# Values stored already spread, routing counted by matrix products, and expert numbers read ahead, in a kernel of four attention layers

## The edit

Four parts:

- The values of the context are written into `vz` in the spread layout at once, stored so (1,536 columns a row instead of 768), and loaded from there straight into `vz`. The copies of the scalar engine in `L1_ca`, their semaphore and the second clearing of `vz` are gone.
- The place of a token is counted by 16 matrix products over the flags of each sequence, where there were two over counts that the vector engine had summed; the vector engine's ten operations for `counts` and `within` and the later addition are gone.
- All 21 expert numbers are read into registers before the first weight load, instead of each before its own load.
- Five context passes run before the first tile and three after the last; the wait for their stores stands at the end of the mixture on the scalar engine, not at the first key copy of the self attention.

```diff
-        ntiles, tile0, until, counts = (in_arena(E, S) for _ in range(4))
-        within = in_arena(B * E, S).rearrange("p (b e) -> p b e", b=B)
-        assert B == E
+        ntiles, tile0, until = (in_arena(E, S) for _ in range(3))
...
-        v_ahead = vz[0:KP, :, H * 32:H * 32 + KC * D]
...
                             sp.wait_ge(av_done, st["group"] + (m - 1) * 4)
-                            sp.wait_ge(values_spread, m - 1)
                         sp.dma_start(kT[:, m % 2], keys_hbm[m].rearrange("p (c k) -> p c k", c=DC)).then_inc(kv_loaded[m % 2], 16)
-                        sp.dma_start(craw[:, m % 2], values_hbm[m].rearrange("p (k d) -> p k d", k=KC)).then_inc(kv_loaded[m % 2], 16)
+                        sp.dma_start(vz[0:KP, m % 2], values_hbm[m]).then_inc(kv_loaded[m % 2], 16)
...
                 def load_w1(t):
                     o = WH * (t % 2)
-                    chosen.append(sp.value_load(expert[0:1, t:t + 1], min_val=0, max_val=E - 1))
...
                 sp.wait_ge(experts_known, 1)
+                chosen = [sp.value_load(expert[0:1, t:t + 1], min_val=0, max_val=E - 1) for t in range(NT)]
                 for t in range(2):
                     load_w1(t)
...
                 pe.wait_ge(flagged, 1)
-                mm(ps[0:S, 2, 0:E], cs("upper", S, S), counts, start=True, stop=True)
-                mm(ps[0:S, 1, 0:E], cs("ones", S, S), counts, start=True, stop=True).then_inc(placed, 1)
-                for m in range(1, 4):
+                upper, all_ones = cs("upper", S, S), cs("ones", S, S)
+                chosen = flags.rearrange("p b e -> p (b e)")
+                mm(ps[0:S, 2, 0:B * E], upper, chosen, start=True, stop=False, skip_group_check=True)
+                for b in range(B - 1):
+                    later = flags[:, b].unsqueeze(1).broadcast_to([S, B - 1 - b, E])
+                    mm(ps[0:S, 2, (b + 1) * E:B * E].rearrange("p (b e) -> p b e", e=E), all_ones, later,
+                       start=False, stop=b == B - 2, skip_group_check=True)
+                for b in range(B):
+                    last = mm(ps[0:S, 1, 0:E], all_ones, flags[:, b], start=b == 0, stop=b == B - 1)
+                last.then_inc(placed, 1)
+                for m in range(1, 5):
                     context_ahead(m)
...
-                pe.wait_ge(ahead_done, 4 * NAHEAD)
+                pe.wait_ge(ahead_done, 5 * NAHEAD)
...
-                for m in range(4, B):
+                for m in range(5, B):
                     context_ahead(m)
...
                     elif name in ("K0", "K1"):
-                        if n > 0 and not blk.cross and isinstance(m, int) and m == 0:
-                            for i in range(2):
-                                act.wait_ge(ahead_stored[i], 32 * (B // 2))
...
-                def spread_values(m):
-
-                    par = parity(m)
-                    act.wait_ge(kv_loaded[par], pair(m) * 32 + 32)
-                    if not isinstance(m, int) or m >= 2:
-                        act.wait_ge(av_done, count(st["group"], 4, m, -4))
-                    for q in range(KC):
-                        dst = vz[0:kp, par, q * H * 32:(q + 1) * H * 32]
-                        dst = bass.AP(tensor=dst.tensor, offset=dst.offset, ap=[list(dst.ap[0]), [64, 8], [48, 2], [1, 16]])
-                        last = go(dst, craw[:, par, q].rearrange("p (a z d) -> p a z d", z=2, d=16), ACT.Copy)
-                    last.then_inc(values_spread, 1)
...
                     for s in steps(b, blk, lag + 1):
-                        if blk.ahead and s == 12 and more(b):
-                            spread_values(b + 1)
...
                     else:
-                        last = go(v_ahead[:, m % 2, 0:2 * D] if c == 0 else v_ahead[:, m % 2, 2 * D:3 * D], W[0:KP, 0:(2 - c) * D], ACT.Copy)
+                        for i, q in enumerate([0, 1] if c == 0 else [2]):
+                            dst = vz[0:KP, m % 2, q * H * 32:(q + 1) * H * 32]
+                            dst = bass.AP(tensor=dst.tensor, offset=dst.offset, ap=[list(dst.ap[0]), [64, 8], [48, 2], [1, 16]])
+                            last = go(dst, W[0:KP, i * D:(i + 1) * D].rearrange("p (a z d) -> p a z d", z=2, d=16), ACT.Copy)
...
-                act.dma_start(values_hbm[m], v_ahead[:, m % 2]).then_inc(ahead_stored[m % 2], 16)
+                act.dma_start(values_hbm[m], vz[0:KP, m % 2]).then_inc(ahead_stored[m % 2], 16)
...
-                for m in range(4):
+                for m in range(5):
                     context_ahead(m)
...
-                for m in range(4, B):
+                for m in range(5, B):
                     context_ahead(m)
+                for i in range(2):
+                    act.wait_ge(ahead_stored[i], 32 * (B // 2))
...
-                link(v.tensor_scalar(flags, rank, float(TOP), None, ALU.is_lt))
-                by_expert = flags.rearrange("p b e -> p e b")
-                v.tensor_reduce(counts, by_expert, AX_X, ALU.add).then_inc(flagged, 1)
-                for b in range(B):
-                    last = v.tensor_tensor(big1[:, b], by_expert, early[:, b].unsqueeze(1).broadcast_to([S, E, B]), ALU.mult)
-                link(last)
-                link(v.tensor_reduce(within, big1, AX_X, ALU.add))
+                v.tensor_scalar(flags, rank, float(TOP), None, ALU.is_lt).then_inc(flagged, 1)
...
-                                            ps[0:S, 2, 0:E].unsqueeze(1).broadcast_to([S, B, E]), ALU.mult, ALU.add))
-                link(v.tensor_tensor(slots, slots, within, ALU.add))
+                                            ps[0:S, 2, 0:B * E].rearrange("p (b e) -> p b e", b=B), ALU.mult, ALU.add))
...
-                if n + 1 == AHEAD_AT:
-                    for i in range(2):
-                        pool.wait_ge(ahead_stored[i], 32 * (B // 2))
-                    pool.memset(vz[:, :, H * 32:KC * H * 32], 0.0).then_inc(zeroed, 1)
...
-    values_hbm = nc.dram_tensor("values_hbm", (B, KP, KC * D), F32).ap()
+    values_hbm = nc.dram_tensor("values_hbm", (B, KP, KC * H * 32), F32).ap()
```

More of the change, by code:

```diff
@@ L442, in build @@
         ahead_stored = [sem("ahead_stored0"), sem("ahead_stored1")]
-        values_spread = sem("values_spread")
         kv_loaded = [sem("kv_loaded0"), sem("kv_loaded1")]
@@ L661, in load_tiles @@
             def load_tiles(n):
-                chosen = []
                 def load_w1(t):
                     o = WH * (t % 2)
-                    chosen.append(sp.value_load(expert[0:1, t:t + 1], min_val=0, max_val=E - 1))
                     sp.dma_start(wml[:, o:o + W1N], mlp_w[n][bass.ds(chosen[t], 1), :, 0:W1N].rearrange("e p n -> p (e n)"))\
@@ L869, in weigh @@
                             wait(pe, out_done, count(st["out"], 1, b))
-                        if blk.ahead:
-                            pe.wait_ge(values_spread, count(0, 1, b, 1))
                         wait_evacuated(pe, blk, st, b, [x for x in blk.pieces if x[0] == "V"])
@@ L1239, in evacuate @@
                     last.then_inc(o_done, 1)
-                def spread_values(m):
-                    par = parity(m)
-                    act.wait_ge(kv_loaded[par], pair(m) * 32 + 32)
-                    if not isinstance(m, int) or m >= 2:
-                        act.wait_ge(av_done, count(st["group"], 4, m, -4))
-                    for q in range(KC):
-                        dst = vz[0:kp, par, q * H * 32:(q + 1) * H * 32]
-                        dst = bass.AP(tensor=dst.tensor, offset=dst.offset, ap=[list(dst.ap[0]), [64, 8], [48, 2], [1, 16]])
-                        last = go(dst, craw[:, par, q].rearrange("p (a z d) -> p a z d", z=2, d=16), ACT.Copy)
-                    last.then_inc(values_spread, 1)
                 for name in blk.pieces:
                     piece(0, name)
-                if blk.ahead:
-                    act.wait_ge(zeroed, 3)
-                    spread_values(0)
                 def body(b):
                     for s in steps(b, blk, lag + 1):
-                        if blk.ahead and s == 12 and more(b):
-                            spread_values(b + 1)
                         if b != B:
```

## What the kernel has to compute

```python
def _fuse_moe(x, ln_g, ln_b, rw, rb, fc1_w, fc1_b, fc2_w, fc2_b):   # layer 0
    h = _ln(x, ln_g, ln_b)
    logits = h @ rw.T + rb
    vals, idx = jax.lax.top_k(logits, K)                # K = 2 of E = 8
    gates = jax.nn.softmax(vals, axis=-1)
    h1 = jax.nn.gelu(jnp.einsum('nd,efd->enf', hf, fc1_w) + fc1_b[:, None, :], approximate=False)
    eo = jnp.einsum('enf,edf->end', h1, fc2_w) + fc2_b[:, None, :]
    gathered = eo[idx_f, jnp.arange(N)[:, None], :]
    mixed = (gathered * gates_f[..., None]).sum(axis=1).reshape(x.shape)
    return x + mixed

# layer 1: self attention, an MLP, cross attention (16 heads of 16), an MLP
xn = _ln(features, ln1a_g, ln1a_b)
x = features + _mha(xn, xn, xn, sa_qw, sa_qb, sa_kw, sa_kb, sa_vw, sa_vb, sa_pw, sa_pb, causal)
x = x + _mlp(_ln(x, ln1b_g, ln1b_b), m1_w1, m1_b1, m1_w2, m1_b2)
xn = _ln(x, ln2a_g, ln2a_b)
x = x + _mha(xn, encoder_output, encoder_output, ca_qw, ca_qb, ca_kw, ca_kb, ca_vw, ca_vb, ca_pw, ca_pb, None)
return x + _mlp(_ln(x, ln2b_g, ln2b_b), m2_w1, m2_b1, m2_w2, m2_b2)
```

## Baseline

| what | value |
|---|---|
| median of 3 runs | 2134.21 us |
| the profiled execution, its own time | 2140.2 us |
| its span in the trace, mean granted clock | 2138.2 us, 0.924 |
| busy: PE, DVE, ACT, POOL | 84%, 62%, 40%, 29% |
| 392 to 429 us (routing, four context passes): PE busy, DMA share, clock | 21.14 us, 0.71, 0.77 |
| 429 to 612 us (21 tiles) | 166.36 us, 0.75, 0.96 |
| 612 to 664 us (four context passes, gathers, start of layer 1) | 32.54 us, 0.53, 0.85 |
| 838 to 1000 us (`L1_ca`): PE, DVE, ACT, POOL busy | 142.46, 129.72, 97.25, 108.76 us |
| POOL scaling L1914 in the chain of 838 to 1000 us | 42.9% |
| ACT spreading copies L1250 | 24, median 404 ns |
| POOL clearing of `vz`, L1976 | 1.80 us, from 768.29 us |
| last context pass, its first PE work to the next layer's | 647.51 to 655.72 us |

### One profiled run, no edit

The page is one execution under the profiler, slowest core; times in us unless marked ns, Lnnn a source line. Parts: engine busy times, 40 slices in busy tenths (PEclk is TensorE's granted clock), DMA queues, the critical chain, the costliest instruction groups (busy, mean ns, idle before and its releaser), DMA issues.

```text
span 2138.2 us, 34227 instructions
## 1 busy us (share of the span) xinstructions
PE 1787.6 (84%) x10630; PEld 1241.0 (58%) x10630; DVE 1327.8 (62%) x3354; ACT 865.3 (40%) x2513; POOL 617.1 (29%) x711
## 2 busy tenths in 40 slices
PE   5969997689878877988869999695986969999888
PEld 4736665588756665555745554482443835555457
DVE  5857776211135876887657766595775956666655
ACT  3635554232225633665234444242331434445421
POOL 2325554200021233766400000130000415455433
PEclk9979998799988988999979999797997979999979
DMA  4000000577851000011100010101001000001100
GB/s 164 31 22 16 15 14 21 185 247 262 273 184 70 0 1 29 31 43 54 64 15 15 8 66 0 49 1 59 1 0 64 6 1 11 21 10 29 51 1 18
DMA packets 38632, 115.07 MB, mean 54 GB/s; under 512 B 2960, under 2 KB 26032, under 8 KB 31360
## 3 DMA queue, kind: packets, MB, share of 16 engines
q1 hardware_dynamic: 32520, 101.63, 14.1%
q10 hardware_dynamic: 4472, 8.45, 1.2%
q0 software_dynamic: 1536, 3.67, 0.6%
HBM read 99.34 MB, written 14.40 MB: 53 GB/s over the span
## 4 chain that ended last, share of the span: by engine, by line
PE 42%; issue 21%; POOL 14%; DVE 13%; ACT 4%; DMA 3%; ACTq 1%; POOLq 0%; SPq 0%; another core or an unknown queue 0%; DVEq 0%
POOL arena L1914 12%; PE ps L959 8%; PE ps L994 4%; PE ps L781 3%; PE ps L833 3%; PE ps L887 3%; PE ps L905 3%; PE ps L1111 3%; DMA arena<-rows_hbm 3%; PE ps L776 3%; PE ps L1095 2%; PE ps L851 2%; PE ps L823 1%; PE ps L1038 1%; DVE stat L1448 1%
## 5 line engine op out<-in xcount | busy, mean ns | idle before, releaser
L1914 POOL TENSOR_TENSOR arena<-arena,rinv 112x375 f32<-112x375 f32 (+1 forms) x448 | 370.6, 829 | 508.2 <-DVE rinv L1581 494.8
L851 PE MATMUL ps<-cst,arena 112*125 112x112 f32 (+1 forms) x1408 | 251.3, 296 | 66.4 <-POOL arena L1914 65.2
L851 PEld LDWEIGHTS ps<-cst,arena 112*125 112x125 f32 (+1 forms) x1408 | 186.4, 182 | 205.8 <-POOL arena L1914 120.8
L1227 ACT ACTIVATE arena<-ps,negmax 112x375 f32<-112x375 f32 (+1 forms) x384 | 190.2, 501 | 169.0 <-DVE negmax L1576 168.6
L1590 DVE COPY arena<-ps 125x336 f32<-125x336 f32 x384 | 191.0, 498 | 35.3 <-PE ps L851 34.8
L1962 POOL TENSOR_TENSOR w_split_sb<-wml,w_split_sb 128x512 fp32r<-128x512 f32 (+1 forms) x40 | 43.7, 1094 | 572.4 <-ACT w_split_sb L1293 570.5
L1576 DVE TENSOR_REDUCE negmax<-ps 112x1 f32<-112x375 f32 (+1 forms) x288 | 158.1, 549 | 81.0 <-PE ps L823 71.4
L959 PE MATMUL ps<-h_split_sb,w_split_sb 128*128 128x448 f32 x768 | 178.2, 382 | 8.3 <-DVE h_split_sb L1704 4.3
L1227 ACT ACTIVATE arena<-arena,negmax 112x112 f32<-112x112 f32 (+1 forms) x256 | 125.5, 491 | 141.8 <-DVE negmax L1565 110.5
L959 PEld LDWEIGHTS ps<-h_split_sb,w_split_sb 128*128 128x128 f32 x768 | 151.8, 199 | 24.0 <-issue 5.9
L776 PE MATMUL ps<-wat,arena 128*125 128x256 f32 (+1 forms) x608 | 152.6, 389 | 3.3 <-ACT arena L1171 1.8
(11 more groups left out here) (217 smaller groups left out, 3165.6 us busy)
## 6 DMA issues: line engine op xcount, KB each, us to landing
wml<-in_wm_L_moe SPq DMA_DIRECT2D x21, 1028.0 KB
wml<-in_wm_L_moe SPq DMA_DIRECT2D x21, 1024.0 KB
craw<-in_ctx SPq DMA_DIRECT2D x34, 375.0 KB
wml<-in_wm_L_m SPq DMA_DIRECT2D x3, 3072.0 KB, 13.9
wat<-in_wa_L_ca SPq DMA_DIRECT2D x2, 2560.0 KB
wml<-in_wm_L_m SPq DMA_DIRECT2D x2, 2048.0 KB, 10.3
keys_hbm<-arena ACTq DMA_DIRECT2D x8, 375.0 KB
values_hbm<-vz ACTq DMA_DIRECT2D x8, 375.0 KB
```

The costliest lines, as they stand in the source:

```text
L851: last = nc.tensor.transpose(ps[0:blk.kp, T_BANK + s % blk.t_banks, o:o + S], buf[:, i * blk.nk + q * blk.kp:i * blk.nk + (q + 1) * blk.kp ...
L1227: last = go(probs[0:S, s % blk.nprobs, i * nk:(i + 1) * nk], src[:, i * nk:(i + 1) * nk], ACT.Exp, scale=-1.0 if blk.mask == "input" else ...
L1914: pool.tensor_tensor(p3, p3, r3, ALU.mult).then_inc(scaled, 1)
```

## A guess before measuring

Expert layer bound by matrix engine and transfers, second cross attention with GpSimd's scaling at 42.9% of its chain; +1.5 - 3 - 1 - 2.5 = -5 gives 2129 us, range 2114 to 2148.

## On the chip

Run time went up by 1.1%.

The changed kernel took 2162.27 us (median of 4 runs, 2155.16 to 2165.61) beside 2137.2 us before (now four runs): a ratio of 1.0113, 95% interval 1.0078 to 1.0149. Timed a second time it took 2154.84 beside 2130.08 us, 1.0107 (1.0064 to 1.0151). It is slower by 1.1%, some 24 us. A ratio need not equal the quotient of the two medians beside it.

A forecast was written before the change was run, and what follows sets the result against it.

The forecast's parts named there:

- wide values: End of layer: values stored twice as wide add 3 us to the last store; loads fit a 21 us batch.
- The reads: Before the first weights: about 0.55 us each, twenty delay weights 11 us, 15 with counting; tile 0 not waiting.
- the other side: Before tile 0: reads of 1.4 us, weights after 440, tile 0 some 15 us later, 2146 us; slower chance 0.24.
- The fifth pass: Ahead of tile 0: ends near 425, tile 0 at 430, +1.5 us; one pass fewer at layer's end saves about 8.
- The moved wait: End of the layer: the 5.30 us wait, moved ahead of the next attention's first scalar copy, gives back 4 us.
- The counting: Before the expert numbers: sixteen products cost about 4.8 us against 0.6 for two, so slots come 4 us later.
- The tile loop: Inside the loop: issues go out 0.55 us earlier, worth something at about 6 of 21 tiles: -3 us.
- The cross attention: Second cross attention: 24 spreading copies of 0.40 us go, mostly beside GpSimd's chain: -2.5 us.

## Afterwards

### Why the prediction was wrong

It said 2129 us, no change, and not above 2148; the kernel took 2162 us. The two causes that runs show are the value transfers and the reads. They overlap, so their prices do not add.

- **The main cause: wide values, moved in transfers of 125 rows.** The prediction charged them at the end of the layer alone, 3 us for the last store and 4 for the wait moved ahead of the next layer, let the cross attention give 2.5 back, and put at nothing what the stores do ahead of tile 0: 4.5 us in all. This is the first step that failed. With the values narrow again and their wait back in its place, all else as changed, the kernel took 2139.0 us beside 2154.8 for the changed one: 15.9 of 24.8 us by the medians, 0.6 of 1.1% by the ratios. By these two traces the end of the layer is 8.0 us longer, about the 7 that were charged, and 7.4 us lie where nothing was: 2.9 at tile 0 and 4.5 in the tile loop. On the kernel before, wide values alone moved tile 0 by 6.4 us (428.6 to 435.0) and lengthened the end by 8.5; the loop was 2.4 us shorter there, so its part is not settled. With the values still wide but moved as 128 rows the kernel took 2140.9 us, 1.0026 of the kernel before, where the changed kernel is at 1.0107 and 1.0113. So it is mostly not the bytes: a load of 125 rows ran at 0.2 to 0.3 of the DMA engines and 92 to 154 GB/s, one of 128 rows at 0.8 to 0.9 and up to 430. The prediction never looked at that share, which stood in the trace of before as well. There, over 16 us from 867.5 us, the keys (128 rows) pass first, then the values' 375 KB in 125 rows at 0.3 for the most part and 99 to 138 GB/s:

```profile
DMA  0100989633332331000000000000000000000001
GB/s 0 41 20 0 142 248 345 234 99 130 131 138 115 131 138 69 0 0 0 0 0 0 0 0 0 0 0 0 0 0 0 0 0 0 0 0 0 0 0 41
```

The narrow values paid it on half the bytes.

- **The reads.** The prediction priced one at 0.55 us and held the delay for hidden, since tile 0 waits for the context passes. This is the second step that failed. In the changed kernel 21 reads took 22.8 us, 1.08 each, in its second trace 1.42; alone on the kernel before 1.40 each. The single read was seen beside a tile, 0.27 us of loading; here all 21 ran in a row while GpSimd scattered the rows. That the scatter makes them slower is not shown. And the delay is not hidden: with the reads ahead alone the row loads stand behind 4.1 MB of weights on the same queue, and the matrix engine sat idle 17.72 us until the rows came, ahead of tile 0. That kernel cost 15.8 us by the medians, 13 by the ratio (2147.9 beside 2132.1, 1.0063). The way that the prediction named for the other side, reads of 1.4 us that move tile 0 by some 15 us, is what this part does alone: 1.40 and 15.5 us. But the tile loop gives 7.9 us of the 15.5 back, so the time does not follow from tile 0 as it said. In the whole change putting the reads back saved nothing that the intervals resolve: 1.0101 for 1.0113 and 1.0107, since five passes with wide stores and the counting reach tile 0 at 444.9 us anyway. Loading the rows ahead of the weights was not tried.

- **The fifth pass.** It was forecast to end near 425, with tile 0 at 430. In the trace of before the fourth pass makes its last copy only at 426.36, and a pass takes about 8 us:

```profile
426.36 0.38 ACT L1350 ACTIVATE vz<-ps 125x256 f32<-125x256 f32 x1 [0.27 <-PE ps L1042]
```

The pass alone, without the rest, moved tile 0 from 428.6 to 436.0, the tile loop gave 7.9 us back and the end of the layer 7.1, so that layer 1's first scores came 7.6 us earlier; the time stayed within its interval (1.0015, 0.999 to 1.0041). With reads ahead the pass does not move tile 0, as it fills the wait for rows: the changed kernel with four and four passes has tile 0 at 446.8 and is at 1.0146 (1.0092 to 1.0199). The direction at the end was right, its size at tile 0 too small. What was left out is that the scalar engine, which copies the results of the passes out, also issues their stores, and was held at one issue for 10.24 us while weights were loading.

- **The moved wait.** Moving the wait for the value stores ahead of layer 1's first scalar copy was forecast to cost 4 us. Measured: from the landed store to the first scores 6.2 us for 0.65, so some 5.5. In the trace this step held. In the time it does not show: with wide values alone and the wait at its old place the ratio is 1.0075, with the moved wait 1.0073.

- **The counting.** Sixteen products for two were forecast to bring the tokens' places 4 us later, and it was 2.4 at the counts (389.15 to 391.53); they come at 391.2 to 392.5 us in the six traces with the products and at 388.6 to 390.2 in the five without. That the vector engine's work was off the path held: it now waits 6.20 us for the products.

- **The tile loop.** It was forecast 3 us shorter, as no read stands before a weight load any more. The changed kernel's loop took 179.2 and 175.0 us in its two traces, for 184.0. The six traces with reads ahead lie at 170.5 to 179.2, the five with reads beside the loads at 176.1 to 184.0. The direction held; the reason is open, for the fifth pass alone, with each read beside its load, shortened the loop as much (176.1) as the reads ahead alone (176.1). And the forecast counted some 6 waits for rows, where the trace of before has 9, 15.7 us in all.

- **The cross attention.** It was forecast 2.5 us shorter without the 24 spreading copies. A sequence took 20.91 us for 21.01, so 0.8 us over eight: GpSimd's scaling has 42.9% of the chain there, and the removed copies stood beside it.

Open: the spans of single traces differ by more than some of these steps. Between the changed kernel's two traces and the one with 128 rows the spans show 1 and 5 us, the medians 14 and more. Of the 24 us that the change cost, its traces place 6.4 and 11.2 ahead of layer 1's first scores. Which part of the difference comes with the lower mean granted clock (0.913 to 0.919 in five runs of the changed kernel, 0.916 to 0.928 in 19 of the kernel before) was not settled. Nor was the cause of the scalar engine's idle of 6 to 11 us between 402 and 418 us, which five traces with reads ahead put to no engine.

### What to carry to other kernels

Before a buffer is widened or a transfer moved nearer to the path, look in the trace at the DMA share while that transfer runs alone: 125 rows moved at about a third of the rate of 128, and three rows of padding were worth some 14 us where cutting scalar work in the cross attention was worth 1. Charge a wider store wherever it is issued, not only where someone waits for the last one. Register reads hoisted out of a loop run in front of everything on their queue: price them where they will stand, not where they stood, and ask which small, urgent transfer is issued behind the ones they delay. When two parts delay the same event on different paths, undoing one shows nothing; each must be tried alone on the kernel before as well.

### What the runs showed of the hardware

A read of one number from on-chip memory into a register took 262 to 969 ns in the kernel before, 268 ns in the median, and up to 2,744 ns in a row of 21 ahead of the first weights, where the medians of six traces were 274 to 699 ns. Each of the 21 with what follows it took 1.08 to 1.42 us. An engine that issues a store can be held by it: 0.34 us is usual for the scalar engine, and holds of 9.88 to 13.17 us stood in seven of the eleven traces while the weights were loading, in that of the kernel before too (10.04 us). Two loads of rows issued behind 4.1 MB of weights on the same queue ended 17.72 us of idle matrix engine, where the median row load of that trace landed 5.9 us after its issue. A transfer of 125 rows passed at 0.2 to 0.3 of the DMA engines and 92 to 154 GB/s, one of 128 rows at 0.8 to 0.9 and 338 to 430 GB/s.
